# A fused AdaLN and LoRA-expert feed-forward: the engine and the staging places of G's rounding, the place of its first store, and the order at the end of the front

### Which function is being tuned?

```python
def cond(x, A, B, ids):                          # rank 16, one of 8 adapters for each batch entry
    Bx = einsum('bni,bri->bnr', x, B[ids])
    return einsum('bnr,bor->bno', Bx, A[ids])    # SCALING is 1
def ffn(x, base_w, base_b, A, B, router_w):      # rank 64, 16 experts
    base_out   = einsum('bsi,oi->bso', x, base_w) + base_b
    res_hidden = einsum('bsi,ri->bsr', x, A)
    probs = softmax(einsum('bsi,ei->bse', x, router_w))
    topw, topi = top_k(probs, 2)
    topw = topw / (sum(topw) + 1e-06)
    combine = sum(one_hot(topi, 16) * topw[..., None], axis=-2)
    return base_out + einsum('bse,bsr,eor->bso', combine, res_hidden, B) * 0.5
out = x + ffn(cond(x, cond_A, cond_B, itok), ...)   # x is (8, 512, 2048), float32; base_w (2048, 2048)
```

### What does the change do?

The rounded part of G's groups 0, 1 and 2 is written by VectorE (`take_g`), right ahead of the subtraction, at n = 40, 72 and 104; before, ScalarE wrote it at n = 34, 66 and 98 and VectorE subtracted at n = 38, 70 and 102. The staging places alternate between `u_r` and `tmp`, where the first three shared `u_r`; a group now waits for the store of the group two back. The store of group 0 is requested ahead of the loads of expert group 4 and of piece 6 of `base_w`. The last group's rounding stays on ScalarE and comes behind that of h; VectorE's subtractions follow the same order. TensorE's wait for G's last subtraction moves from the end of the front to the second tile of batch 0. ScalarE's copy into `bxp`, which lies in `tmp`, waits for two stores of G in batch 0.

```diff
--- before.py
+++ after.py
@@ -149,7 +149,7 @@
         bias_n = xT[:, XRING // 2:, :].rearrange("p a t -> p (a t)")
         bT_all = xT[:, 0:XRING // 2, :].rearrange("p a t -> p (a t)").rearrange("p (j n k) -> p j n k", n=NAD, k=RK)
         grT = tmp[0:E, :, :].rearrange("e a t -> e (a t)").rearrange("e (b g k) -> e b g k", b=NB, k=RK)
-        g_out = [f32(u_r[:, 0, 0, :, :])] * (W_GROUPS - 1) + [tmp[:, :, :]]
+        g_out = [f32(u_r[:, 0, 0, :, :]), tmp[:, :, :]] * (W_GROUPS // 2)
 
         ps = ctx.enter_context(nc.psum_tensor("ps", [P, 8, BANK], F32))
         HB, ACC, MISC, BXB = 2, 4, 6, 7
@@ -215,7 +215,7 @@
         E_SLOT = (0, 1, 2, 0, 1, 2, 0, 1, 2, 0, 1, 3, 0, 3, 1, 0)
         E_FRESH, EIN_AT = 11, 103
         PIECE_AT, X0_AT = {26: 5, 51: 6, 63: 7}, 31
-        GHI_AT, GLO_AT = 34, 38
+        GLO_AT = 40
         XRES_AT, XQ_AT = 96, 110
         EB = 0
 
@@ -331,9 +331,9 @@
             load_w(sp, 5, (0, 1))
             load_experts(sp, 3, 0)
             load_x0(sp, (0, 1))
+            store_g(0)
             load_experts(sp, 4, 0)
             load_w(sp, 6, (0, 1))
-            store_g(0)
             load_experts(sp, 5, 0)
             load_w(sp, 7, (0, 1))
             store_g(1)
@@ -495,12 +495,11 @@
                     ins = copy(dst[:, l], src[l * R:(l + 1) * R])
                 ins.then_inc(s_ec, 1)
 
-            def g_hi(g):
-
-                act.wait_ge(s_wmm, (g + 1) * 2 * KD)
-                need(act, s_gst, 16 * g)
-                if g == W_GROUPS - 1:
-                    act.wait_ge(s_ulo, 2)
+            def last_g_hi():
+
+                g = W_GROUPS - 1
+                act.wait_ge(s_wmm, NW)
+                act.wait_ge(s_ulo, 2)
                 copy(g_out[g][:, 0, :].bitcast(F32R), ps[:, ACC + g % 2, :]).then_inc(s_ghi, 1)
 
             def h_hi(b, c):
@@ -516,8 +515,8 @@
                     load_xquad(act, f.n + 1, REFILL_AT[m], range(NQ // 2, NQ))
                 if m == BXP_AT:
                     act.wait_ge(s_bxq, f.n * KD + KD)
-                    if f.n == 1:
-                        act.wait_ge(s_gst, 16 * W_GROUPS)
+                    if f.n < 2:
+                        act.wait_ge(s_gst, 16 * W_GROUPS if f.n == 1 else 32)
                     need(act, s_ulo, f.n * 2)
                     copy(bxp, ps[:, BXB, :]).then_inc(s_bxp, 1)
                 if m == EXP_AT:
@@ -559,17 +558,15 @@
                 if n == XQ_AT:
                     act.wait_ge(s_wt, 7 * KD)
                     load_xquad(act, 1, 0, (2, 3))
-                if n >= GHI_AT and n % (2 * KD) == GHI_AT % (2 * KD):
-                    g_hi(n // (2 * KD) - 1)
                 if n in E_AT:
                     copy_experts(E_AT[n])
                 if n in SLOT_AT:
                     if SLOT_AT[n] in UP_AT:
                         act.wait_ge(s_gst, 16 * (W_GROUPS - 1))
                     slot(first, SLOT_AT[n], False)
-            g_hi(W_GROUPS - 1)
             act.wait_ge(s_wmm, NW)
             h_hi(first, 0)
+            last_g_hi()
             act.wait_ge(s_wt, NW)
             load_xquad(act, 1, 1, (2, 3))
 
@@ -661,6 +658,13 @@
                 for q in range(2):
                     dve.tensor_scalar(to_q[:, q], by_q[:, q], mask[:, q:q + 1], None, ALU.mult)\
                        .then_inc(s_table, 1)
+
+            def take_g(g):
+
+                dve.wait_ge(s_wmm, (g + 1) * 2 * KD)
+                need(dve, s_gst, 16 * (g - 1))
+                dve.tensor_copy(g_out[g][:, 0, :].bitcast(F32R), ps[:, ACC + g % 2, :]).then_inc(s_ghi, 1)
+                g_lo(g)
 
             def g_lo(g):
 
@@ -778,11 +782,11 @@
                         dve.wait_ge(s_biaslo, 1)
                     x_transpose(first, j)
                 if n >= GLO_AT and n % (2 * KD) == GLO_AT % (2 * KD):
-                    g_lo(n // (2 * KD) - 1)
+                    take_g(n // (2 * KD) - 1)
                 if n - SLOT_LAG in SLOT_AT:
                     slot(first, SLOT_AT[n - SLOT_LAG], False)
+            h_lo(first, 0)
             g_lo(W_GROUPS - 1)
-            h_lo(first, 0)
 
             def step(b, f):
                 for c in range(OC):
@@ -869,6 +873,8 @@
                 if t == 0:
                     pe.wait_ge(s_gm[c], b.n * 64 + 64)
                     pe.wait_ge(s_hlo, (b.n * OC + c) * 2 + 2)
+                if b.n == 0 and m == 1:
+                    pe.wait_ge(s_glo, W_GROUPS)
                 need(pe, s_out, b.n * MT + m - 1)
                 tok_t = slice(t * P, (t + 1) * P)
                 for h in range(2):
@@ -926,8 +932,6 @@
                     slot(first, SLOT_AT[n])
                 if n == H_AFTER:
                     h_products(first, 0)
-            pe.wait_ge(s_glo, W_GROUPS)
-
             def step(b, f):
                 for c in range(OC):
                     if c < OC - 1:
```

### What did one profiled run look like?

How to read it: one execution, slowest core, us unless ns; L and a number is a source line. 1 busy time by engine, 2 the same in 40 slices (tenths; PEclk the granted TensorE clock), 3 DMA queues, 4 the chain that set the end, 5 groups by cost and what they waited for, 6 DMA issues and landing times.

```text
span 485.6 us, 6138 instructions
## 1 busy us (share of the span) xinstructions
PE 421.7 (87%) x2240; PEld 281.2 (58%) x2240; DVE 312.1 (64%) x699; ACT 109.3 (22%) x166; POOL 48.0 (10%) x54
## 2 busy tenths in 40 slices
PE   0583598697787989999999999999999999999996
PEld 0463387564554656556755655675565567556575
DVE  1791665797745556675577667557766755776453
ACT  0011003244553333102301310230131023013200
POOL 3540000000120001201200120120012012001100
PEclk9998579799898999999999999999999999999999
DMA  8999978949999579889988998898999899745844
GB/s 241 345 322 323 325 228 253 309 121 297 302 269 196 175 254 346 315 276 294 355 269 282 366 319 287 291 356 268 283 363 328 273 298 354 274 144 175 306 187 174
DMA packets 90228, 135.30 MB, mean 279 GB/s; under 512 B 5397, under 2 KB 43285, under 8 KB 90197
## 3 DMA queue, kind: packets, MB, share of 16 engines
q1 hardware_dynamic: 63556, 102.07, 63.7%
q10 hardware_dynamic: 26642, 32.84, 23.3%
HBM read 99.24 MB, written 35.65 MB: 278 GB/s over the span
## 4 chain that ended last, share of the span: by engine, by line
PE 65%; DVE 13%; DMA 11%; ACTq 4%; issue 3%; ACT 2%; SPq 1%; POOL 0%; DVEq 0%
PE ps L859 12%; PE ps L876 12%; PE ps L877 10%; PE ps L878 10%; PE ps L889 6%; PE ps L879 5%; DMA xbuf<-in_L_ffn_base_w 4%; DVE xT L693 4%; DMA early_u<-in_L_ffn_B 4%; PE ps L814 3%; PE ps L824 3%; DVE h_r L674 3%; DVE early L634 3%; DMA g_hilo<-u_r 2%; DVE xbuf L802 2%
## 5 line engine op out<-in xcount | busy, mean ns | idle before, releaser
L802 DVE TENSOR_TENSOR xbuf<-ps,xbuf 128x512 f32<-128x512 f32 x128 | 87.0, 680 | 110.2 <-PE ps L879 110.0
L876 PE MATMUL ps<-h_r,u_r 128*128 128x512 f32 x256 | 109.9, 429 | 7.1 <-DVE xbuf L802 7.1
L824 PE MATMUL ps<-early 128*128 128x256 f32 x256 | 68.0, 418 | 39.3 <-DVE early L634 21.1
L877 PE MATMUL ps<-h_r,u_r 128*128 128x512 f32 x256 | 100.7, 393 | 0.0
L878 PE MATMUL ps<-h_r,u_r 128*128 128x512 f32 x256 | 100.3, 392 | 0.0
L824 PEld LDWEIGHTS ps<-early 128*128 128x128 f32 x256 | 51.3, 211 | 51.0 <-DVE early L634 26.1
L876 PEld LDWEIGHTS ps<-h_r,u_r 128*128 128x128 f32 x256 | 48.3, 189 | 48.3 <-issue 20.8
L634 DVE STREAM_TRANSPOSE early<-xbuf 128x256 f32<-128x256 f32 x128 | 67.3, 586 | 11.7 <-DMA xbuf<-in_L_ffn_base_w 7.6
L693 DVE STREAM_TRANSPOSE xT<-xbuf 128x512 f32<-128x512 f32 x112 | 72.1, 682 | 1.2 <-PE ps L814 1.2
L859 PE MATMUL ps<-bexpT,cur 128*32 128x512 f32 x512 | 62.2, 603 | 3.9 <-DVE h_r L674 3.2
L463 ACT ACTIVATE h_r<-ps 128x512 fp32r<-128x512 f32 x64 | 35.8, 594 | 91.1 <-issue 56.3
(11 more groups left out here) (64 smaller groups left out, 219.9 us busy)
## 6 DMA issues: line engine op xcount, KB each, us to landing
out<-xbuf SPq DMA_DIRECT2D x31, 1024.0 KB, 7.0
xbuf<-in_x SPq DMA_DIRECT2D x30, 1024.0 KB, 7.0
xbuf<-in_x SPq DMA_DIRECT2D x28, 512.0 KB, 8.2
xbuf<-in_x ACTq DMA_DIRECT2D x28, 512.0 KB, 8.9
xbuf<-in_L_ffn_base_w SPq DMA_DIRECT2D x16, 512.0 KB, 15.6
xbuf<-in_L_ffn_base_w ACTq DMA_DIRECT2D x16, 512.0 KB, 18.9
gm_r<-g_hilo SPq DMA_DIRECT2D x128, 32.0 KB, 6.5
early_u<-in_L_ffn_B SPq DMA_DIRECT2D x14, 256.0 KB, 8.1
```

The lines of the kernel that those rows point to most:

```text
L802: dve.tensor_tensor(xs, ps[:, ACC + t % 2, :], xs, ALU.add).then_inc(s_out, 1)
L824: pe.matmul(ps[:, ACC + g // 2 % 2, g % 2 * WN:(g % 2 + 1) * WN], a_t[:, s, :], wT[:, n % RING, :], start=(s == 0), stop=(s == KD - 1)).th ...
L876: pe.matmul(acc, u_r[:, b.q, 0, h, tok_t], hi, start=(h == 0), stop=False)
L877: pe.matmul(acc, u_r[:, b.q, 0, h, tok_t], lo, start=False, stop=False)
```

### What were the times without the change?

| | before |
|---|---|
| device time, median of 3 | 484.76 us (483.92 to 485.2) |
| the profiled execution's own time | 487.79 us |
| its span | 485.6 us |
| mean granted TensorE clock | 0.965 |
| busy: TensorE, VectorE, ScalarE, GpSimd | 87%, 64%, 22%, 10% |
| moved | 135.30 MB, mean 279 GB/s |

### Did it help?

Change in run time: -3.4%.

| | before | changed |
|---|---|---|
| device time, median of 4 | 484.34 us | 467.79 us |
| ratio, with its 95% interval | | 0.9655 (0.962 to 0.9689) |
| the profiled execution's own time | 487.79 us | 467.02 us |
| its span | 485.6 us | 464.8 us |
| mean granted TensorE clock | 0.965 | 0.981 |

The change takes 16.6 us off by these medians. The kernel before has a fourth execution here, so its median is 484.34 us and no longer 484.76 us. One execution of the changed kernel was disturbed (1439.55 us) and is left out of the ratio, though the median of 4 counts it; the other three took 467.02, 467.15 and 468.44 us.

A forecast was written before the change was run, and what follows sets the result against it. The prediction took the front to end on a load, with a DMA floor, and TensorE to bound the kernel behind it. Its sum was 484.8 - 13 - 2 = about 470 us, range 463 to 478.

The forecast's parts named there:

- Idle time taken from VectorE: Front, up to transpose 96: three VectorE waits, 22.9 us, less three copies of about 0.6 us: 21 us at most.
- Why VectorE had waited the first time: Front, group 0 of G: VectorE's 13.35 us wait ended when ScalarE had got rid of its requests for x.
- Why it had waited the second time: Front, group 1 of G: the 7.28 us wait for group 0's store goes, as group 1 has its own staging place.
- The floor of the DMA engines: Front's loads: about 36 MB by 130 us need at least 113 us; the landing comes 12 to 15 us earlier.
- The last expert load: End of the front: the expert group landed 17.80 us after its request, behind 4 MB of x; that wait stays or grows.
- h ahead of the last rounding: End of the front: putting h ahead of the last rounding takes some 1.5 to 2 us off TensorE's path.
- Behind the front everything only shifts: After the front: the kernel is bound by TensorE and only shifts in time.
- The way to the other side: DMA engines the whole limit up to 130 us; only VectorE's added 1.8 us seen: 486.5 us; chance of slower 0.02.

### Why was the prediction right, and in which steps it was not?

**The main cause.** The kernel takes 467.8 us instead of 484.3 because the loads of its first part, the front, no longer pause. Before, VectorE stood idle 13.35 us for the rounding of the first group of G (the small product that the front computes), written by ScalarE behind its own DMA requests, and 7.28 us for the second group's, which waited for the first group's store to land. The requests for the next loads wait for VectorE's transposes, some of them through TensorE's work, so the DMA engines ran dry: 34 GB/s between 69.0 and 74.7 us, 242 GB/s between 60 and 120 us, against 338 after. Up to the expert load on which the front ends both kernels move 36.2 MB, in 130.2 us at 278 GB/s and in 112.7 us at 321 GB/s. Runs that bring one wait back show both at work, and that the time follows the landing of the front's last expert load:

| kernel | median, us | first wait, us | second wait, us | GB/s, 60 to 120 us | last expert load lands at, us |
|---|---|---|---|---|---|
| before | 484.34 | 13.35 | 7.28 | 242 | 130.24 |
| before, ScalarE asks for x behind the rounding | 481.84 | 6.78 | 9.03 | 268 | 125.38 |
| changed, one staging place and the late store request | 475.93 | none | 11.74 | 291 | 121.77 |
| changed, ScalarE rounds | 474.51 | 10.31 | 1.50 | 297 | 119.69 |
| changed, h behind the last rounding | 469.19 | none | none | 335 | 112.43 |
| changed, late store request alone | 467.93 | none | none | 335 | 112.93 |
| changed, one staging place alone | 467.35 | none | 4.38 | 332 | 112.87 |
| changed | 467.79 | none | none | 338 | 112.78 |

The waits, rates and landings are those of one profiled execution each; the runs share three sets of runs of the kernel before, with medians of 484.3 to 485.2 us.

**Idle time taken from VectorE.** The prediction counted three waits, 22.9 us, less three new copies, 1.8 us: 21 us at most for reaching transpose 96. The request released there came 20.0 us earlier, so the size was right, but partly by luck. The third wait, 2.25 us, ended at 115.08 us, behind transpose 96 at 106.44 us, and so does not belong in the count, nor does its copy. Two waits of 20.6 us less two copies of 1.3 us are 19.3 us, and more than that arrived. The sum lacked TensorE's clock: after 11.97 us of idle time TensorE had run at the lower of its two levels, with a granted clock of 0.50 between 52 and 60 us, and VectorE then waited 5.4 us for 32 of its products; in the changed kernel that wait is 2.4 us.

**Why VectorE had waited the first time.** The prediction put it to ScalarE's requests for x. That was half of it. With only those requests moved behind the rounding, the wait fell from 13.35 to 6.78 us; the rest is what ScalarE does ahead of them. The change removes both, so the sum did not suffer.

**Why it had waited the second time.** The prediction credited the new staging place. With one place and the early request the kernel took 467.35 us, with two places and the late request 467.93 us: either is enough, and the place is not needed for this time. What matters is that they are not both missing: 475.93 us, 8.1 us more (7.2 us by the gains over the runs of before measured beside each).

**The floor of the DMA engines.** The prediction put a floor of 113 us, about 36 MB at 320 GB/s, under the landing of the last expert load, and expected that landing, at 130.2 us before, 12 to 15 us earlier. It landed at 112.8 us, 17.5 us earlier in the two profiled executions. The 2 to 5 us of pauses that the forecast kept above the floor did not stay. Whether the term was also too small in the medians is open: these differ by 16.6 us, and less the 2.4 us between the landing and the first tile and the 0.9 us behind it, some 13 us are left as an estimate. The profiled execution of before was 3.4 us slower than its median, and no trace shows where those sat. That the floor was met to 0.2 us is luck in part: 320 GB/s is no ceiling, as the changed kernel moved 307 GB/s in its first 60 us and 338 GB/s in the next 60.

**The last expert load.** "That wait stays or grows" was wrong: from request to landing it took 17.80 us before and 15.66 us after.

**h ahead of the last rounding.** Expected 1.5 to 2 us. TensorE's wait ahead of the second products of h is 1.50 us, and 3.24 us with the order put back, a difference of 1.74 us; the kernel before also has 3.24 us. Its products of h took 2.57 us, at a granted clock of 0.69, where they now take 1.92 us, which makes the 2.4 us. The medians with and without the new order differ by 1.4 us, which the intervals alone would not tell from nothing.

**Behind the front everything only shifts.** 336.0 us before and 335.1 us after, from the first tile to the end. This was right.

**The way to the other side.** The prediction's rival had the DMA engines as the whole limit already before the change, and 486.5 us. Their 242 GB/s between 60 and 120 us refuted it in the old trace; in that stretch the limit began to bind only once both long waits were gone. Four kernels without them, with 332 to 338 GB/s, have their last expert load land within 0.5 us of one another.

The sum of 470 us was 2.2 us above the result. It held because its two terms, 13 us for the front's loads and 2 us for h, were near 13 and 2.4 us; the count of idle time under the first had an error and an omission that pulled opposite ways.

### What carries over to other kernels?

An engine that also requests DMAs is a poor place for a small copy that another engine waits on: look at what stands ahead of the copy in that engine's program order, not at its busy share (22% here). Such a wait can cost more than its length, as another engine idles behind it and may come back at the lower clock. When a wait is taken out of a chain that feeds loads, look for the next one. A store requested sooner may land later after its request, as it now queues behind loads that used to be done. And work out the floor, bytes up to a point over the rate of a saturated stretch: it says how much of the removed idle time can arrive. At it a further wait may cost nothing, as the one of 4.38 us here.

### What did the runs show of the hardware?

Requesting a DMA is not cheap when much is queued. In the kernel before, a request for 1 MB of x took ScalarE 5.16 us at 45.9 us, with the DMA engines at 323 GB/s between 40 and 50 us; two requests of the same line for `base_w`, 512 KB each, took ScalarE 6.46 us at 18.2 us and 1.27 us at 73.7 us, after the DMA engines had run dry. The request of G's first store took SyncE 0.45 us at 74.7 us in the kernel before and 5.07 us at 48.4 us in the changed one, right behind SyncE's requests for x. Busy DMA engines alone do not make it slow: with ScalarE rounding again the same request took SyncE 0.41 us at 53.1 us, 5.1 us behind the end of its requests for x, at 330 GB/s between 50 and 56 us.

The Trainium skill's page "DMA: Bandwidth & Descriptors", section "Issuing engines are not separate DMA queues", says that DMAs of all issuing engines run on the same 16 DMA engines, and that using several saves only the time to initiate them, which is "usually small relative to the DMA itself". The first part agrees with this trace: the store of G, requested by SyncE, took 23.0 us to land at 48.4 us, with 4 MB of x requested by SyncE and ScalarE ahead of it, and 12.0 us at 74.7 us. On the second part, ScalarE's request for x of 5.16 us was a fifth of the 25 us or so that such a load took to land. Small beside the DMA is not small for the engine, though: ScalarE's two requests for x ahead of its rounding were 6.6 us of a wait on VectorE.
